# A sandwich of two attention and two feed-forward layers: four PSUM banks for the maxima products, two for the scores

**Profiler page.** The page is one execution under the profiler, slowest core; times in us unless marked ns, Lnnn a source line. Parts: engine busy times, 40 slices in busy tenths (PEclk is TensorE's granted clock), DMA queues, the critical chain, the costliest instruction groups (busy, mean ns, idle before and its releaser), DMA issues.

```text
span 770.8 us, 9718 instructions
## 1 busy us (share of the span) xinstructions
PE 740.6 (96%) x3570; PEld 513.1 (67%) x3570; DVE 451.4 (59%) x1017; ACT 360.7 (47%) x606; POOL 265.7 (34%) x215
## 2 busy tenths in 40 slices
PE   6999998999999999999998899999999999999996
PEld 4468887888888788788876455555555454343884
DVE  5667875421211424611668898777887888234685
ACT  3545655433343433332320555555565666887122
POOL 2665556654358565433500301012100103021233
PEclk9999999999999999999999999999999999999998
DMA  8902001252322232220593870001000000000011
GB/s 331 371 28 97 1 1 41 110 185 82 108 95 85 82 123 82 82 83 0 87 150 46 104 106 3 1 2 54 3 1 1 2 1 1 15 0 1 1 55 55
DMA packets 15988, 51.55 MB, mean 67 GB/s; under 512 B 2435, under 2 KB 3331, under 8 KB 14534
## 3 DMA queue, kind: packets, MB, share of 16 engines
q1 hardware_dynamic: 15942, 50.95, 23.8%
HBM read 41.11 MB, written 2.10 MB: 56 GB/s over the span
## 4 chain that ended last, share of the span: by engine, by line
PE 82%; DVE 8%; POOL 3%; DMA 3%; issue 2%; ACT 1%; SPq 0%; POOLq 0%; DVEq 0%
PE psum L1335 10%; PE psum L1337 9%; PE psum L1336 9%; PE psum L1582 8%; PE psum L1495 8%; PE psum L1594 8%; PE psum L1366 7%; PE psum L1368 7%; PE psum L1367 7%; PE psum L1340 4%; DMA qt<-ql 3%; DVE psum L797 2%; POOL wo_raw L1217 2%; PE psum L1585 2%; DVE rowmax L801 2%
## 5 line engine op out<-in xcount | busy, mean ns | idle before, releaser
L1156 ACT ACTIVATE probs<-psum 128x512 f32<-128x512 f32 x288 | 160.9, 603 | 90.6 <-PE psum L1582 58.5
L1175 POOL TENSOR_TENSOR rstd<-ve,mhalf 128x1 f32<-128x1 f32 x64 | 37.1, 579 | 324.8 <-DVE ve L623 316.1
L1495 PE MATMUL psum<-kt,qt 112*128 112x512 f32 (+3 forms) x384 | 129.8, 395 | 3.6 <-DMA qt<-ql 1.5
L801 DVE TENSOR_REDUCE rowmax<-psum 128x1 f32<-128x512 f32 (+2 forms) x176 | 113.7, 685 | 23.0 <-PE psum L1495 11.0
L1210 POOL TENSOR_TENSOR wf_lo<-wf_raw,wf_hi 128x1536 fp32r<-128x1536 f32 x28 | 98.1, 3504 | 74.4 <-ACT wf_hi L949 74.3
L1582 PE MATMUL psum<-qt,kt 112*128 112x512 f32 x288 | 120.0, 439 | 2.1 <-DVE mt_lo L774 1.6
L1582 PEld LDWEIGHTS psum<-qt,kt 112*128 112x128 f32 x288 | 53.2, 189 | 62.2 <-ACT probs L1156 50.0
L695 DVE TENSOR_TENSOR hid<-silu,psum 128x512 f32<-128x512 f32 x28 | 19.2, 687 | 127.3 <-PE psum L1368 116.3
L1495 PEld LDWEIGHTS psum<-kt,qt 112*128 112x128 f32 x384 | 70.4, 193 | 29.9 <-DVE rowmax L797 10.3
L797 DVE CUSTOM_DVE_ANT_0 psum<-psum,late 128x512 f32<-128x512 f32 (+1 forms) x128 | 77.5, 647 | 18.2 <-PE psum L1495 17.3
L1366 PE MATMUL psum<-mt_hi,wf_hi 128*128 128x512 f32 x224 | 87.6, 391 | 0.3 <-PE psum L1337 0.3
(11 more groups left out here) (158 smaller groups left out, 1302.7 us busy)
## 6 DMA issues: line engine op xcount, KB each, us to landing
wf_raw<-in_wf SPq DMA_DIRECT2D x28, 768.0 KB, 4.4
wo_raw<-in_wo SPq DMA_DIRECT2D x9, 1024.0 KB, 12.5
x<-in_x SPq DMA_DIRECT2D x8, 256.0 KB, 8.1
wq_raw<-in_wq SPq DMA_DIRECT2D x8, 256.0 KB, 4.7
qt<-qh SPq DMA_DIRECT2D x8, 256.0 KB, 11.7
qt<-mt_hi SPq DMA_DIRECT2D x8, 256.0 KB, 11.9
out<-x SPq DMA_DIRECT2D x8, 256.0 KB, 2.0
we_raw<-in_we SPq DMA_DIRECT2D x4, 382.0 KB, 7.0
```

The lines of the kernel that those rows point to most:

```text
L801: dve.tensor_reduce(rowmax[:, b, part, q, j:j + nh], s1_bank(use)[:, 0:nh * kw].rearrange("p (h k) -> p h k", h=nh), X, ALU.max)\
L1156: act.activation(probs[:, use % P_BUFS, :], s2_bank(use), ACT.Exp).then_inc(p_ready, 1)
L1495: ins = pe.matmul(dst[:, i * kw:(i + 1) * kw], qt[0:STK, j + i, cols(t)], kt[:, q, k0:k0 + kw], start=(i == 0), stop=not diagonal, skip_gr ...
```

**Timings so far.**

- time, median of 3: 770.21 us
- time of the profiled execution: 773.18 us
- its span in the profile: 770.8 us
- TensorE matmul busy: 740.6 us (96%)
- VectorE busy: 451.4 us (59%)
- ScalarE busy: 360.7 us (47%)
- chain that ended last: PE 82%, DVE 8%, POOL 3%, DMA 3%, issue 2%, ACT 1%
- granted TensorE clock: 0.99 of full speed

**Reference program.**

```python
qkv = hidden_states @ Wqkv
scores = jnp.einsum('bqhd,bkd->bhqk', q, k) * scale
alibi = slopes[:, None, None] * (pos_k - pos_q).astype(jnp.float32)
causal = pos_k <= pos_q
scores = jnp.where(causal[None, None], scores + alibi[None], NEG_INF)
probs = jax.nn.softmax(scores, axis=-1)
attn = jnp.einsum('bhqk,bkd->bqhd', probs, v).reshape(B, S, H)
return attn @ Wo
```

**Modification.** The number of banks for the maxima products goes from three to four and that for the scores from three to two: bank 6 changes hands. The five banks of the last tile keep their number and begin with 0, 1, 6 in place of 6, 0, 1. The number of a use picks its bank and the use that it waits for, so both waits follow the two counts.

```diff
--- before.py
+++ after.py
@@ -60,7 +60,7 @@
 CHUNK_ROWS = PAIRS * SPAN * D1 // P
 QKV = HID + P
 VW = 32
-S1_BUFS, S2_BUFS, P_BUFS = 3, 3, 12
+S1_BUFS, S2_BUFS, P_BUFS = 4, 2, 12
 LEAD, DELAY = 3, 3
 EARLY_THIRD = 12
 
@@ -366,9 +366,9 @@
         FOLD = [psum[:, b, :] for b in FOLD_BANKS]
         GATE, UP, Y1 = psum[:, 0, :], psum[:, 1, :], psum[:, 2:6, :]
         QP, KVP, VT = [psum[:, 0, :], psum[:, 1, :]], [psum[:, 7, :], psum[:, 4, :]], psum[:, 5, :]
-        S1 = [psum[:, b, :] for b in (2, 3, 7)]
-        S2 = [psum[:, b, :] for b in (0, 1, 6)]
-        S2_LAST = [psum[:, b, :] for b in (6, 0, 1, 2, 3)]
+        S1 = [psum[:, b, :] for b in (2, 3, 7, 6)]
+        S2 = [psum[:, b, :] for b in (0, 1)]
+        S2_LAST = [psum[:, b, :] for b in (0, 1, 6, 2, 3)]
         PV, BG = psum[:, 5, :], psum[:, 4, :]
         O3, L3 = [psum[:, b, :] for b in (0, 1, 5, 6)], [psum[:, 2, 0:LG], psum[:, 3, 0:LG]]
         HT = psum[:, 7, 0:2 * P]
```

**Predicted.** The prediction took TensorE, in program order, to set the pace, with exponentials and maxima just behind. Score losses of 9 and 2 us less 7 us from the fourth maxima bank gave +4 us, so 774.2 us, range 766 to 782.

**Outcome.** Change in run time: +0.79%.

| | before | changed |
|---|---|---|
| median, first series (8 runs each) | 769.75 us | 776.66 us (772.66 to 780.67) |
| ratio, first series | | 1.0079 [1.0049, 1.0108] |
| median, second series (21 and 9 runs) | 770.98 us | 774.16 us |
| ratio, second series | | 1.0047 [1.0028, 1.0067] |
| the traced execution: time, span, clock | 773.18, 770.8, 0.99 | 772.66, 770.7, 0.992 |

What follows compares the result with a forecast made beforehand.

Steps and rivals of the forecast that it cites:

- TensorE sets the pace and the two kinds of wait trade against each other: Around the change TensorE sets the pace; maxima products wait less for reductions, score products more for exponentials, no work added.
- In one tight slot: Third and fourth score products, at 600.06 and 600.53 with three banks, start at 600.4 and 600.9; slot loses about 0.4 us.
- The score products lose 0.2 us in each of 45 slots, 9 us: Score products waiting for exponentials with two banks: mean loss 0.2 us over 45 slots, 9 us, some slots losing nothing.
- They lose about 0.6 us in each of three slots behind the last maxima product, 2 us: Three slots with nothing between the scores: fourth product near 659.5 instead of 658.90, 0.6 us each, about 2 us.
- The fourth maxima bank gives 7 us: Between 466 and 655 us, about half of 12.7 us of maxima loads idle behind reductions is won back: 7 us.
- The sum, 9 + 2 - 7 = 4: Whole kernel: score losses of 9 and 2 us less 7 us gained at the maxima products, +4 us.
- The strongest other way: VectorE's backlog makes maxima products the real brake: 7 us gained, 3 lost, about 766 us; chance of over 0.2% faster 0.24.
- The time, 774.2 us: Whole kernel: 774.2 us, range 766 to 782; chance of slower by over 0.2% 0.63, within 0.2% 0.13.

**Why the prediction was right, and where its terms were off.**

The main cause: with two PSUM banks for the scores, TensorE waits for the exponential two products back. Between the ninth exponential and the last one of the first slot of the last tile, at full clock in all traces, taking one score bank away and changing nothing else but the order of the last tile's banks cost 5.3 us: 228.9 us with three banks for the maxima products and three for the scores, 234.3 with three and two. The fourth maxima bank gave 1.9 us back, 232.4 in the changed kernel. The balance is 3.5 us. The two slots ahead of that stretch took 7.4 us before and 7.6 with four and two, where both had full clock, which makes 3.7. The measured times are 3.6 us apart by the ratio of one series (1.0047 [1.0028, 1.0067]) and 6.1 by that of the other (1.0079 [1.0049, 1.0108]).

- **TensorE sets the pace and the two kinds of wait trade against each other.** Right. Weight loads of score products held by an exponential went from 60 to 122 over the span, loads of maxima products held by a reduction from 54 to 7.
- **In one tight slot, at 599 us in the trace before, the third and fourth score products start about 0.34 and 0.37 us later.** Right in kind: 0.26 and 0.36. But the slot grew by 0.23 only, since a maxima wait at its end went away at the same time.
- **The score products lose 0.2 us in each of 45 slots, 9 us.** Too large, the worst-sized term. Up to the last maxima product, two score banks with three maxima banks cost 5.3 - 1.9 = 3.4 us. Of the 51 slots in that stretch 12 grew, by 0.10 to 0.37 us each and 3.1 us in all; the other 39 changed by less than 0.1 each. The estimate took half the loss of one tight slot as the mean of all, while in most slots the program had enough between the scores.
- **They lose about 0.6 us in each of three slots behind the last maxima product, 2 us.** Right in sum: four slots lost 0.71, 0.49, 0.47 and 0.23 us, 1.9 in all. With the third score bank given back there, the last three were as fast as before.
- **The fourth maxima bank gives 7 us.** Too large: 1.9. Half of the idle time of the loads, 12.7 us, was counted (6.4, rounded up) as if the score banks stayed three. With two score banks and three maxima banks those waits had already fallen from 17.1 to 7.6 us over the span, and the same microseconds can't be won twice. Of the 5.5 us of idle time that the fourth bank then took away, about a third was time of TensorE, not half.
- **The sum, 9 + 2 - 7 = 4.** The traces give 3.4 + 1.9 - 1.9 = 3.4 for the same terms. The two large terms were 5.6 and 5.1 us too high and nearly cancelled. The direction follows from the mechanism, but that the size came so near was luck.
- **The strongest other way, 766 us, with VectorE as the real brake.** It didn't come: the maxima waits went and the kernel was slower. But part of its reasoning holds, as score waits seem to have filled time that maxima waits would have taken: 9.5 us of idle loads (17.1 - 7.6) went when the score banks became two.
- **The time, 774.2 us.** One series gave 776.66, the other 774.16. The intervals of the two ratios overlap, and the 2.5 us between them are not explained: the changed kernel's granted clock was 0.982 to 0.993 in the first and 0.987 to 0.995 in the second, so lower clock is a candidate; for the kernel before the clocks of the first series are not known. That was not tested.

That the length of the exponential sets the hold was shown by halving it. With only 256 of 512 columns in each, the other half of the results left out, and the banks of the changed kernel, the third score product of that tight slot started 0.98 us after the first, 1.18 with whole exponentials: 0.20 sooner, while an exponential of 512 columns took 598 ns on average and one of 256 took 385. The time was 765.3 us, 5.5 us under the kernel before. That is more than the change had cost. Part of it has nothing to do with two banks, as the rest of the last tile, whose scores go over five banks, became 1.4 us shorter too; the two parts were not told apart.

The Trainium skill, "ScalarE: Activation LUTs", section "What ACT_TABLE_LOAD costs", states 186 ns + 0.833 ns per column for immediate scale and bias, with 93 ns of overlap between neighbours. Worked out from that page, an estimate is 612 and 399 ns, and 519 ns between starts of whole exponentials. The trace agrees on the durations within 4%, and its starts, 0.47 to 0.50 us apart, are 4 to 9% closer.

**What to carry to other kernels.**

Where two rotations of PSUM banks share one in-order engine, don't price each one's waits on its own: time lost at one can give the other's reader time to catch up, so add both only after an experiment with one of them changed. A rotation of two needs the next product to be later than product, handshake and reader together, here 1.18 us behind the one two places before in that tight slot and 1.08 at the least; where the program puts them closer, a third bank pays. Count those places in the trace in place of taking one slot as typical: in the kernel before, 37 of 222 score products ahead of the last tile started less than 1.18 us after the one two places before, and they fall short of it by 7.8 us in all. That is nearer to the 5.3 us that two banks cost than the 9 + 2 of the prediction. When two phases differ in what they need, change the assignment at the boundary: one bank given back for the last slots returned 1.2 of 1.9 us.

**What the runs showed of the hardware.**

The first slot of the scores starts after TensorE had idled 1.6 to 2.1 us, and the clock granted there differed from kernel to kernel. With three maxima and two score banks it was low for 6.8 us in all three traces, here the second (time, then busy and count of PE, PEld, DVE, ACT, POOL, then clock, DMA share, GB/s):

```profile
424.00:430.00 6.00, 5.56 (x18) 3.37 (x16) 4.12 (x15) 3.56 (x5) 3.95 (x5) 0.56 1.00 129
430.00:440.00 10.00, 9.78 (x44) 4.83 (x43) 8.55 (x32) 5.49 (x10) 0.00 (x0) 0.92 1.06 133
```

0.56 of full speed from 424 to 430 us is mostly the lower level of 1.2 GHz. The first slot then took 4.97 us in each of the three. With four and two it took 3.47 us where 3.4 us at the lower clock reached into it, and 3.06 at full clock; before, at full clock, 2.53. The longer idle time did not go with the longer low stretch: TensorE had idled 1.6 us ahead of the 6.8 us, and 2.1 us ahead of the 3.4 us. What decides it is not shown.

Later the many short waits did not bring the clock down. The changed kernel:

```profile
420.00:440.00 20.00, 17.68 (x76) 9.81 (x74) 17.22 (x64) 11.12 (x18) 7.35 (x8) 0.91 0.88 112
...
550.00:580.00 30.00, 29.68 (x158) 14.82 (x154) 25.89 (x68) 19.70 (x35) 1.73 (x3) 1.00 0.01 2
...
610.00:640.00 30.00, 29.92 (x149) 15.29 (x147) 24.30 (x57) 18.23 (x33) 0.87 (x3) 1.00 0.00 1
```

The Trainium skill, "TensorE: Matmul & The Clock Gate", section "A second HAM failure mode: psum-queue depth-cycling", tells of a kernel whose short idle times between groups of products, as it cycled through banks, made the clock swing. Here the granted clock was 1.00 from 440 to 720 us in both kernels, with 122 waits as with 60. Had the clock swung here in the same way, it would have made the stage longer; the stage was longer by its waits alone.
